# Windowed attention beside other matmuls: value products of two attentions issued together at even steps

## What was changed

At an even step TensorE now issues the value products of the attentions four and three steps back, and after them the turn of the one two steps back. At an odd step it issues the turn only. Before, each step had a turn and behind it one value product. The last group has a fixed order of its own; there, one product that used to be issued by then is added to its beginning.

```diff
                     if g or s > 1:
                         between[s]()
-                    for act_on, back in ((turn, 2), (attend, 3)):
+                    for act_on, back in ((attend, 4), (attend, 3), (turn, 2)):
                         at = steps_of(g, p, s, back)
-                        if is_group(at[0]):
+                        if is_group(at[0]) and (act_on is turn or s % 2 == 0):
                             act_on(*at)
 
             def last(g):
...
-                scores(*at(0)), attend(*at(-3)), values(g, 0), turn(*at(-2)), scores(*at(1)), latent_v_turn(g)
+                scores(*at(0)), attend(*at(-4)), attend(*at(-3)), values(g, 0), turn(*at(-2)), scores(*at(1)), latent_v_turn(g)
```

## What the kernel has to compute

```python
x = x + attn(layernorm(x))            # x: (8, 2048, 512) f32
x = x + ffn(layernorm(x))             # 512x512 weights quantised to 4 bits, plus a rank-16 term

# attn: local attention, 16 heads of 32, blocks of 128 queries, window of 128 keys
scores = einsum('bhnqd,bhnkd->bhnqk', qb, kb) * scale       # own block and the one before
scores = where(allowed, scores, NEG)
attn   = softmax(scores, axis=-1)
local  = einsum('bhnqk,bhnkd->bhnqd', attn, vb)             # the value products
...                                   # a latent attention gives `remote`, a gate mixes the two
mixed  = gate * local + (1.0 - gate) * remote_h
return mixed @ out_w + out_b
```

## Baseline

| | before |
|---|---|
| time, median of 3 runs | 452.82 us (450.38 to 508.42) |
| profiled execution, its time | 450.9 us |
| its span, slowest core | 449.2 us |
| TensorE matmul busy | 398.4 us, 89% |
| TensorE weight load busy | 274.3 us, 61% |
| VectorE busy | 390.4 us, 87% |
| ScalarE busy | 283.1 us, 63% |
| GpSimd busy | 291.4 us, 65% |
| TensorE's share of the chain that ended last | 71% |
| value products (L588), matmuls | 1024, 41.9 us busy |
| turns (L573), matmuls | 256, 40.4 us busy |

### Profiler output for the unedited kernel

How to read it: one execution, slowest core, us unless ns; L and a number is a source line. 1 busy time by engine, 2 the same in 40 slices (tenths; PEclk the granted TensorE clock), 3 DMA queues, 4 the chain that set the end, 5 groups by cost and what they waited for, 6 DMA issues and landing times.

```text
span 449.2 us, 11729 instructions; the slowest of 8 cores (444.3 to 449.2 us)
## 1 busy us (share of the span) xinstructions
PE 398.4 (89%) x4234; PEld 274.3 (61%) x4234; DVE 390.4 (87%) x834; ACT 283.1 (63%) x992; POOL 291.4 (65%) x282
## 2 busy tenths in 40 slices
PE   0385989679989999999999999999999999989776
PEld 0263578347855886578657865786568765655432
DVE  4898869999997999899989998999899869999761
ACT  1454747978884587458754885478647855796421
POOL 3983204665885787578757785678757764866881
PEclk9997688989998999999999999999999999999998
DMA  6985301342126222572245223523343332000301
GB/s 183 293 207 146 100 4 26 81 94 86 25 64 150 72 47 50 147 129 44 61 119 149 48 66 96 165 49 72 83 130 49 72 88 78 1 3 0 95 26 70
DMA packets 45897, 38.95 MB, mean 87 GB/s; under 512 B 29888, under 2 KB 30912, under 8 KB 45840
## 3 DMA queue, kind: packets, MB, share of 16 engines
q1 hardware_dynamic: 43872, 38.03, 32.5%
q0 software_dynamic: 416, 0.17, 0.3%
q10 hardware_dynamic: 1552, 0.01, 0.2%
HBM read 15.64 MB, written 4.19 MB: 44 GB/s over the span
## 4 chain that ended last, share of the span: by engine, by line
PE 71%; DVE 10%; ACT 8%; issue 4%; POOL 3%; DMA 3%; SPq 1%; DVEq 0%; POOLq 0%; ACTq 0%
PE wide L542 46%; PE ps_loc L588 6%; PE ps_pt L573 6%; PE ps_prev L556 4%; PE ps_own L564 3%; DMA stage<-L_attn_qkv_w 2%; DVE prob L1464 1%; PE wide L744 1%; PE wide L668 1%; ACT lat_s L954 1%; DVE prob_t L1481 1%; PE wide L691 1%; ACT prob L899 1%; ACT qk_f L927 1%; ACT prob L890 1%
## 5 line engine op out<-in xcount | busy, mean ns | idle before, releaser
L1225 POOL TENSOR_TENSOR prob<-prob,pinv 128x512 f32<-128x512 f32 x64 | 66.7, 1043 | 82.5 <-DVE pinv L1473 82.5
L899 ACT ACTIVATE prob<-prob,ebias 128x128 f32<-128x128 f32 x256 | 100.0, 391 | 2.1
L542 PE MATMUL wide<-xT,wqk 128*128 128x256 f16 x768 | 94.7, 283 | 4.3 <-DVE wqk L397 4.1
L542 PEld LDWEIGHTS wide<-xT,wqk 128*128 128x128 f16 x768 | 77.2, 102 | 16.1 <-DVE wqk L397 4.1
L890 ACT ACTIVATE prob<-ps_prev 128x512 f32<-128x512 f32 x60 | 35.5, 592 | 65.1 <-PE ps_prev L559 65.1
L1157 POOL TENSOR_TENSOR qk_s<-qk_f,qk_s 128x512 f16<-128x512 f32 x32 | 38.3, 1196 | 30.4 <-DVE qk_s L1555 30.4
L1480 DVE TENSOR_TENSOR prob_t<-ps_pt,prev_t 128x512 f32<-128x512 f32 x64 | 42.9, 670 | 11.5 <-PE ps_pt L573 11.1
L1464 DVE COPY_PREDICATED prob<-own_mask,ps_own 128x512 f32<-128x512 int32 x64 | 46.7, 729 | 4.4 <-ACT prob L890 2.5
L899 ACT ACTIVATION_READ_ACCUMULATOR prob<-prob,ebias 128x1 f32 x256 | 47.8, 187 | 0.0
L1468 DVE TENSOR_REDUCE negm<-prob 128x4 f32<-128x512 f32 x64 | 43.9, 686 | 2.2
L542 PE MATMUL wide<-wffn,yT 128*128 128x512 f16 x192 | 45.5, 389 | 0.0
(11 more groups left out here) (238 smaller groups left out, 840.1 us busy)
## 6 DMA issues: line engine op xcount, KB each, us to landing
q_st<-qk_s SPq DMA_DIRECT2D x96, 64.0 KB, 2.0
k_st<-qk_s SPq DMA_DIRECT2D x96, 64.0 KB, 2.0
xin<-L_attn_x SPq DMA_DIRECT2D x8, 512.0 KB, 4.2
stage<-L_attn_x SPq DMA_DIRECT2D x8, 512.0 KB, 4.7
y<-stage SPq DMA_DIRECT2D x16, 256.0 KB, 2.1
stage<-L_attn_qkv_w SPq DMA_DIRECT2D x4, 512.0 KB, 9.8
vals<-L_attn_qkv_w SPq DMA_DIRECT2D x1, 1024.0 KB, 14.7
prob_t<-L_attn_rkv_w SPq DMA_DIRECT2D x1, 512.0 KB, 12.9
```

The costliest lines, as they stand in the source:

```text
L542: mm = pe.matmul(outp, lhs(a, k), rhs(b, k), start=(t == 0), stop=(t == len(terms) - 1))
L899: ins = act.activation(prob[:, slot(g, s), h, :], prob[:, slot(g, s), h, :], ACT.Exp, scale=r_exp, bias=ebias[:, s % 2, h:h + 1], accum_ou ...
L1225: pool.tensor_tensor(prob[:, slot(g, s)], prob[:, slot(g, s)], pinv[:, s % 2].unsqueeze(2).to_broadcast([P, HQ, P]), ALU.mult).then_inc(no ...
```

## Timing with the edit

Run time went down by 0.69%.

| | before | after |
|---|---|---|
| time, median of 7 runs each | 450.68 us | 447.80 us |
| ratio of the times | | 0.9931, 95% interval 0.9911 to 0.9951 |
| span of the profiled execution, slowest core | 449.2 us | 445.8 us |
| mean span of its 8 cores | 446.8 us | 442.6 us |
| TensorE matmul busy | 398.4 us | 396.4 us |

The change makes the kernel 0.7% faster: clear of the noise, and inside 2%. Executions in which cores of one die ran at a lower granted clock than the rest, such as one of 508.42 us of the kernel before, are in no ratio; they move the median of the kernel before by 0.15 us at most, and the medians of the two filled kernels at the end of the experiments leave them out.

The account below looks back on a forecast made before the run. Where the change acts, TensorE was taken to bound the kernel, with VectorE close behind. From 452.8 us, 6 us came off for 25 pairs and 0.5 us went back for VectorE: 447.0 us, range 442 to 452.

Parts of the forecast that it names:

- What saves the time: In TensorE's stream, two value products in a row pay one entry and one exit less, up to 0.37 us.
- The price of a pair: At each pair of value products on TensorE, part of the 0.37 us is overlap, so 0.25 us is saved.
- A group's length: One group of 256 tokens was taken to last some 37 us, with TensorE busy throughout.
- VectorE's reserve for a group: VectorE's slack of about 2 us a group was said to cover the 1 us that a group loses.
- later turns eating into VectorE's reserve: Even-step turns come about 0.6 us later and eat a few tenths of VectorE's slack; 0.5 us off for all.
- the way to 454 us: VectorE held at two even steps a group by 0.5 us becomes the limit; 7 groups x 1 us; no own chance given.
- The size of the sum: Whole kernel: 25 of some 27 pairs at 0.25 us save 6 us, VectorE costs 0.5 us; about 447 us.
- no new wait: Buffers of turned probabilities stay two deep and come free just ahead of the turn, so no new wait appears.

## Afterwards

### Why the prediction was right in direction and too large in size

**What saves the time: right.** The prediction said that two value products in a row save an entry to and an exit from the 32-column tiling. That is the main cause of the measured gain. The changed kernel takes 45.29 us for a group where the kernel before takes 46.23 us. With a turn put between the two products of an even step, and nothing else altered, a group took 46.26 us and the kernel 452.0 us against 450.8 us before: all of the gain was gone. With the pair behind the turn it took 45.26 us, and with the order of turn and single product exchanged at every step 46.10 us. That it is the tiling and not the type of the operands shows in the weight loads: from the turn (f32) to the scores (f16), both over all 128 columns, no gap is left, while between a 128x32 product and the turn, both f32, there are 0.20 us. The Trainium skill, page "TensorEngine Tiling (Array Packing)", says that changing the tiling mode drains TensorE; the traces agree, with gaps of 0.17 and 0.20 us in the weight loads on the two sides of a lone product, and one such set fewer for each pair. The traces show the idle time itself, not the array running empty in it.

**The price of a pair: right.** It was put at 0.25 us, less than the 0.37 us of gaps in the weight loads, since part of them overlaps with running matmuls. It measured 0.94 / 4 = 0.235 us.

**A group's length: wrong, with little effect on the sum.** The prediction read stretches of 36 and 37 us of the trace as groups. A group takes 46.23 us. The 4 pairs in it were counted from the code, so the saving didn't use the slip. VectorE's reserve for a group did: it was taken as some 2 us, and is 3.25 us (busy for 42.98 of 46.23 us).

**VectorE: too dark.** Half a microsecond was taken off for later turns eating into VectorE's reserve, and the way to 454 us had VectorE become the limit. Its wait for the turn at the idle step was 1.69 us where it had been 1.53 us, and an undisturbed group still gained the full 0.94 us, so it held nothing up there. Its total wait for turns rose by 5.6 us, from the slowest core of one kernel to that of the other. Of this 1.0 us lies at the last group's first step, 1.5 us in a fall of the clock at 390 us, and 2.2 us in three waits at 104 to 116 us.

**The size of the sum: the step that failed.** The prediction counted 25 pairs at full price, about 6 us, took off 0.5 us for VectorE, and expected no new wait: 5.8 us in all. The medians differ by 2.9 us. That 447.0 us was forecast and 447.8 us measured is partly luck: with more runs the median of the kernel before came down from 452.8 to 450.7 us. The main cause of what is missing is the clock and the ends: the last group's first step lost 0.87 us, and the slowest core, which is the one that counts, lost 1.5 us more to a fall of the clock. The mean core of the profiled executions gained 4.1 us, and its terms are:

- Groups 1 to 6 hold 24 pairs, worth 24 x 0.235 = 5.6 us. They gave 1.94 + 3.39 + 0.78 = 6.1 us, of which 1 us in group 1 is more than its 4 pairs can give. It goes with the clock: before, the granted clock fell for 3.4 us between 130 and 138 us on every core; after, on none. What such a fall costs shows in the kernel with turn and product exchanged, which had it on 7 cores: group 1 took 46.43 to 46.51 us on these, and 45.07 us on the eighth. Part of this gain went again: in the changed kernel group 1 took 45.7 us on two cores whose fall of the clock at the start lasted until 101 and 103 us, and 44.1 to 44.5 us on the others. The prediction had nothing of this, so the 1 us is luck.
- Group 0 gave nothing: 43.9 us in both. The prediction had allowed for that, in the main.
- Groups 2 to 5 gave 0.4 us less than 4 x 0.94. In some groups the scores of the new group came after a gap. On the slowest core the keys' last copy was issued at 276.3 us, it took 2.0 us to land, and the scores' weights were loaded at 278.44 us after 0.43 us of idle time. One group earlier the last copy was issued at 229.9 us and the weights were loaded at 232.68 us, with 0.8 us in hand. That the copy was the thing waited for is inferred from these times.
- The last group's first step lost 0.87 us. A product was added to its beginning, and the two products stand unpaired in effect: the second waits for VectorE's masking of a turn that was issued just before. The chain "scores, product, values" of the kernel before and of the changed one:

```profile
375.15 0.40 PE L556 MATMUL ps_prev<-k_st,q_st 96*128 96x128 f16 x4
...
376.31 0.65 PE L588 MATMUL ps_loc<-prob_t,vals 128*32 128x128 f32 x16 [0.51 <-DVE prob_t L1481]
376.89 2.76 PE L542 MATMUL wide<-wv,xT 128*128 128x512 f16 x12
```

```profile
369.21 0.39 PE L556 MATMUL ps_prev<-k_st,q_st 96*128 96x128 f16 x4
...
369.78 0.64 PE L588 MATMUL ps_loc<-prob_t,vals 128*32 128x128 f32 x16
371.23 0.64 PE L588 MATMUL ps_loc<-prob_t,vals 128*32 128x128 f32 x16 [0.80 <-DVE prob_t L1481]
371.81 2.76 PE L542 MATMUL wide<-wv,xT 128*128 128x512 f16 x12
```

  From scores to values it was 1.74 us and is 2.60 us. This new wait is what the prediction had put at nothing. It is read from the traces; no run took it back alone.
- The start took 0.5 us, and the rest behind the last group's first step 0.6 us. Of the latter, 0.4 us is the fall of the clock told below, 1.5 us on 2 of 8 cores. The start differs from core to core in one kernel by up to 5 us (93.1 to 98.0 us in the kernel before), so 0.5 us there says nothing.

The metric takes the slowest core, and that one gained 3.4 us: in the changed kernel it had one more fall of the clock, at 390 to 393.4 us, that the kernel before had on no core.

```profile
384.00:388.00 4.00, 3.50 (x82) 2.90 (x79) 3.90 (x9) 3.88 (x15) 2.23 (x3) 1.00 0.01 4
388.00:392.00 4.00, 2.64 (x15) 1.45 (x16) 4.00 (x7) 3.97 (x15) 2.49 (x3) 0.75 0.02 4
392.00:396.00 4.00, 4.00 (x34) 2.07 (x33) 2.18 (x5) 2.31 (x14) 1.95 (x2) 0.82 0.00 0
```

The column behind the five engines is the granted clock. A feed-forward product that began in there (390.78 us) took 4.07 us where an unslowed one took 2.75 us. Of the 8 cores, 2 had this fall in that execution (the other at 387.6 us), and 4 in the kernel whose five waits of TensorE behind 404 us were filled with unused matmuls. It accounts for most of the 1.7 us that the slowest core lost behind the last group's first step.

**The falls of the clock behind 404 us are not the rest; the one at 388 us is part of it.** Filling TensorE's waits behind 404 us with unused matmuls took those falls away and gave 2.0 us to the kernel before and 1.8 us to the changed one, in the mean of their cores (2.2 us if the fall at 388 us, which more cores had in the filled one, is counted apart), so they explain no gap between the two. The fall at 388 to 394 us came on 4 cores of the filled changed kernel. Its rest behind the last group's first step took 69.1 to 69.4 us there and 67.7 us on the 4 other cores, against 67.6 to 67.8 us on all cores of the filled kernel before. What stays open is why this fall comes on some cores and kernels and not on others. The instructions around it and TensorE's waits of 0.46, 0.72 and 0.65 us there are the same before and after. It came on 4 or 5 cores of 8 with the pair behind the turn, with turn and product exchanged, and with only three waits filled, and on none with the turn between the two products.

### What to carry to other kernels

Where products in small array tiles stand between products in whole-array tiles, count the changes of tiling and put the small ones side by side; here each merged pair of the steady groups was worth 0.235 us, and nothing in the busy column of TensorE shows it, only the weight loads' gaps and the length of a group do. Price such a change from the steady part, then walk through the first and last groups by themselves: a hand-ordered end that gets one more product up front can give back a whole group's gain. When a fall of the clock looks like the missing time, look for its counterpart in the other trace before believing it, and fill the waits in both kernels.

### What the runs showed of the hardware

- A lone 128x32 value product between 128x128 work has 0.17 us and 0.20 us of idle weight loading on its sides; two in a row load their 32 sets of weights in 0.81 us without a gap between them. Behind f16 products of 512 columns the gap at entry was 0.42 us, for a lone product and for a pair alike, where a turn in the same place had 0.12 us.
- Two kinds of products in 128x32 tiles, the gate's and the values', followed each other without a gap, and a change from f32 to f16 without a change of tiling had none either.
- In the changed kernel the granted clock went to its lower level, 1.2 GHz for 2.4 GHz, on 7 of 8 cores within 0.6 us of the end of a wait of 0.44 us, which followed one of 1.38 us with short products between them. With three waits filled it fell on all 8 cores some 17 us later, at the next waits, of 1.7 and 1.4 us; with those filled too there was no fall up to the last matmul.
- The same instructions with the same waits drew a fall in one kernel and none in another whose steps were only some us earlier or later. The start and the last stretch made the end-to-end times of kernels with nearly equal steady groups differ: 46.26 and 46.10 us a group went with 452.0 and 453.1 us, while 46.23 us went with 450.8 us.
